# DLRM tower with two CIN layers: the fourth and fifth casts of f1 placed after banks 0 and 1, and their low parts made back to back on GpSimd

**Profile.** The page is one execution under the profiler, slowest core; times in us unless marked ns, Lnnn a source line. Parts: engine busy times, 40 slices in busy tenths (PEclk is TensorE's granted clock), DMA queues, the critical chain, the costliest instruction groups (busy, mean ns, idle before and its releaser), DMA issues.

```text
span 239.2 us, 3891 instructions; the slowest of 8 cores (235.2 to 239.2 us)
## 1 busy us (share of the span) xinstructions
PE 231.7 (97%) x1031; PEld 184.1 (77%) x1031; DVE 212.8 (89%) x590; ACT 201.1 (84%) x685; POOL 154.2 (64%) x117
## 2 busy tenths in 40 slices
PE   7959998999999999999999999999999999999996
PEld 5857775878877877788878887788778887888785
DVE  2549899989999999989998999989998999779981
ACT  3348999699979997999889997999799988988851
POOL 4714779371699557892798369863748165987950
PEclk9999999999999999999999999999999999999999
DMA  5456957958929399549936695939981355780000
GB/s 113 100 112 160 262 124 138 281 136 197 242 34 183 78 217 194 114 95 226 219 75 129 112 266 112 178 72 203 214 162 37 68 89 108 181 207 0 3 0 0
DMA packets 19727, 32.53 MB, mean 136 GB/s; under 512 B 3001, under 2 KB 9658, under 8 KB 19706
## 3 DMA queue, kind: packets, MB, share of 16 engines
q0 software_dynamic: 7856, 15.21, 36.5%
q1 hardware_dynamic: 11706, 16.50, 24.8%
q10 hardware_dynamic: 144, 0.59, 0.9%
HBM read 16.69 MB, written 0.92 MB: 74 GB/s over the span
## 4 chain that ended last, share of the span: by engine, by line
PE 85%; DVE 7%; DMA 2%; another core or an unknown queue 2%; issue 2%; ACT 1%; DVEq 0%; ACTq 0%
PE ring L918 24%; PE ring L920 23%; PE ring L919 23%; PE acc L890 3%; PE acc L896 3%; PE acc L891 2%; DVE acc_dve L703 2%; DMA w_raw<-in_w 2%; DVE prod L646 2%; DVE lo L652 1%; PE ring L1031 1%; DVE f1l L786 1%; DMA rows_sb<-in_rows 1%; PE acc L900 1%
## 5 line engine op out<-in xcount | busy, mean ns | idle before, releaser
L703 DVE SCALAR_TENSOR_TENSOR acc_dve<-ring,ecol,acc_dve 128x128 f32<-128x128 f32 x392 | 107.2, 340 | 4.9 <-ACT acc_pool L540 3.3
L918 PE MATMUL ring<-f1l,c0h 128*128 128x512 f32 x256 | 102.5, 400 | 0.8 <-DVE c0l L678 0.7
L920 PE MATMUL ring<-f1h,c0l 128*128 128x512 f32 x256 | 100.9, 394 | 0.0
L919 PE MATMUL ring<-f1h,c0h 128*128 128x512 f32 x256 | 100.8, 394 | 0.0
L540 ACT ACTIVATE scaled_t<-ring,ecol 128x128 f32<-128x128 f32 x318 | 92.5, 419 | 9.8 <-PE ring L920 7.7
L918 PEld LDWEIGHTS ring<-f1l,c0h 128*128 128x128 f32 x256 | 48.2, 188 | 15.5 <-DVE c0l L678 1.6
L920 PEld LDWEIGHTS ring<-f1h,c0l 128*128 128x128 f32 x256 | 48.1, 188 | 11.2
L919 PEld LDWEIGHTS ring<-f1h,c0h 128*128 128x128 f32 x256 | 48.2, 188 | 10.4
L388 POOL DMA_DIRECT2D acc_pool<-scaled_t x30 | 31.3, 1054 | 26.7 <-ACT scaled_t L540 25.7
L356 POOL DMA_INDIRECT emb<-in_table,table_row x32 | 35.9, 1123 | 7.8 <-issue 7.4
L540 ACT ACTIVATE acc_pool<-ring,ecol 128x128 f32<-128x128 f32 x112 | 37.0, 410 | 0.0
(11 more groups left out here) (119 smaller groups left out, 235.5 us busy)
## 6 DMA issues: line engine op xcount, KB each, us to landing
acc_pool<-scaled_t POOLq DMA_DIRECT2D x18, 512.0 KB, 5.8
eshift<-scratch SPq DMA_DIRECT2D x28, 256.0 KB
acc_pool<-scaled_t POOLq DMA_DIRECT2D x12, 256.0 KB, 7.1
e<-scratch SPq DMA_DIRECT2D x42, 64.0 KB
w_raw<-in_w SPq DMA_DIRECT2D x8, 256.0 KB, 4.1
e<-scratch SPq DMA_DIRECT2D x7, 256.0 KB
acc_pool<-w_raw POOLq DMA_DIRECT2D x3, 512.0 KB
scratch<-emb SPq DMA_DIRECT2D x14, 64.0 KB
```

The lines of the kernel that those rows point to most:

```text
L703: nc.vector.scalar_tensor_tensor(out=acc, in0=t, scalar=e, in1=acc, op0=ALU.mult, op1=ALU.add).then_inc(mac_done, 1)
L918: pe.matmul(o, ch, f1l[:, h:h + HPB], start=True, stop=False)
L919: pe.matmul(o, ch, f1h[:, h:h + HPB], start=False, stop=False)
L920: pe.matmul(o, cl, f1h[:, h:h + HPB], start=False, stop=True).then_inc(filled, 1)
```

**Old kernel.**

| what | value |
|---|---|
| median of 3 runs | 241.0 us (240.75 to 241.56) |
| the profiled execution | 241.23 us |
| span of its slowest core (core 1) | 239.2 us |
| cores of die 0 / die 1 | 236.9 to 239.2 / 235.2 to 235.7 us |
| busy of the span: PE, DVE, ACT, POOL | 97%, 89%, 84%, 64% |
| PE, DVE, ACT busy in 20 to 30 us (10 us) | 9.46, 9.24, 9.16 us |
| PE, DVE, ACT busy in 30 to 40 us (10 us) | 9.29, 10.00, 10.00 us |
| PE, DVE, ACT busy in 50 to 60 us (10 us) | 10.00, 9.16, 9.94 us |
| mean granted TensorE clock of core 1 | 1.000 of full speed |

**Task.**

```python
def _cin_forward(inputs, filters):          # inputs: (1024, 32 fields, 32)
    x0 = inputs
    prev = inputs
    outs = []
    for W in filters:                       # filter_0 (1, 32*32, 128), filter_1 (1, 32*128, 128)
        z = jnp.einsum('bhd,bmd->bhmd', x0, prev)
        b, h, m, d = z.shape
        z = z.reshape(b, h * m, d)
        cur = jnp.einsum('bpd,pn->bnd', z, W[0])
        cur = jax.nn.relu(cur)
        prev = cur
        outs.append(cur)
    result = jnp.concatenate(outs, axis=1)
    return jnp.sum(result, axis=-1)

e = jnp.stack([tbl_0[ids[:, 0]], ..., tbl_31[ids[:, 31]]], axis=1)
z = _cin_forward(e, (L0_rec_filter_0, L0_rec_filter_1))
h = jnp.concatenate([z.reshape(z.shape[0], -1), dense_ctx], axis=1)
h = jnp.maximum(h @ W_top1 + b_top1, 0.0)
h = jnp.maximum(h @ W_top2 + b_top2, 0.0)
y = h @ W_top3
```

**Change tried.** The cast of group 3 moves from behind bank 1 to behind bank 0 (ahead of the cast of chunk 0's second half, `round_c0(1)`), the cast of group 4 from behind bank 4 to behind bank 1. GpSimd makes the low parts of both after the second gather of chunk 2, where before one stood after the second and one after the third gather. A constant `F1_NEXT` names the end of the loads that chunk 1's spread issues; with its value of 5 the loads are issued as before.

```diff
-F1_EARLY = 4
+F1_EARLY, F1_NEXT = 4, 5
 F1_POOL = (3, 4)
-F1_AT = {3: 1, 4: 4, 5: 12, 6: 14, 7: 19}
+F1_AT = {3: 0, 4: 1, 5: 12, 6: 14, 7: 19}
...
                 if c == 1:
-                    load_f1(F1_EARLY)
+                    for n in range(F1_EARLY, F1_NEXT):
+                        load_f1(n)
...
                 if c == 1:
-                    for n in range(F1_EARLY + 1, GROUPS1):
+                    for n in range(F1_NEXT, GROUPS1):
                         load_f1(n)
...
             for j in range(GATHERS):
                 gather(2, j)
-                if j > 0 and j <= len(F1_POOL):
-                    low_f1(F1_POOL[j - 1])
+                if j == 1:
+                    for n in F1_POOL:
+                        low_f1(n)
```

**Effect.** The kernel needs nearly the same time, 0.39% less.

The changed kernel takes 240.09 us in the median of 16 executions, against 240.97 us for the kernel before: a ratio of 0.9961 (95% interval 0.9948 to 0.9975), so 0.94 us less (0.60 to 1.25). A few executions take about a tenth longer, with a lower granted TensorE clock on one die (one of these 16: 267.28 us, at 0.82 to 0.89 of full speed there), and ratios leave them out. The profiled execution took 239.67 us.

A forecast was written before the change was run, and what follows sets the result against it. TensorE, without idle time from 50 us on, was taken as the bound; of its earlier 1.48 us of waits for DVE, DVE's 1.28 us would win about 1.25 us, giving 239.75 us. Predicted 239.8 us, range 239.2 to 240.7 us.

The forecast's parts named there:

- DVE is the late engine from 30 to 40 us: In 30 to 40 us DVE is busy without a break and TensorE waits for it, because one product took 1.95 us.
- it would be 1.28 us earlier behind it: After chunk 1's first product, taking 0.67 instead of 1.95 us, DVE comes 1.28 us earlier in all that follows.
- ScalarE has room for the cast of group 3: The cast, some 0.6 us, goes into the 0.84 us in which ScalarE waited for TensorE, so ScalarE pays nothing.
- the gathers, now closer to the product, held it up: Slower case: gathers at 28.2 to 30.6 us make DVE's product end 0.5 us later, 241.5 us; chance of slower 0.05.
- a shift of TensorE before 50 us reaches the end: From 50 us on TensorE has no idle time, so time won earlier shows in the kernel's end.
- The sum: TensorE waited 1.48 us for DVE, DVE comes 1.28 us sooner, so the gain is about 1.25 us: 239.75 us.
- the two waits named: TensorE's waits for DVE: 1.07 us for the low part of chunk 1's first product, 0.41 us for one of f1.
- on all cores alike: The gain of about 1.25 us, to 239.75 us, was to come equally on every core.

**Why the prediction was right.**

**The forecast and the time.** The forecast was 239.8 us, within 239.2 to 240.7 us, by a gain of 1.25 us. Measured are 240.09 us and a gain of 0.94 us (0.60 to 1.25).

**The main cause.** The change makes the kernel faster because DVE's first product of chunk 1 no longer waits for a GpSimd instruction. Before, the product took 1.95 us beside GpSimd's low part of f1's group 4; after, it takes 0.68 us. On the late-starting cores, which end last, the transpose that closes chunk 0 on TensorE comes 27.4 us after the first fill instead of 28.7 us. The whole kernel went from 240.97 to 240.09 us, a ratio of 0.9961 (0.9948 to 0.9975).

**That it is this, and not ScalarE's earlier casts as such, is shown from both sides.** The kernel before, with nothing but a wait that starts GpSimd's low part 0.05 us later, so that the product goes first, has the product at 0.68 us and its transpose at 27.5 us, and took 239.49 us against 241.08 us on the same chip, a ratio of 0.9926 (0.9903 to 0.9949; of these 1.6 us, 0.2 us lie outside the cores' spans). The kernel with the early casts, but with the low part started just ahead of the product, has the product at 1.75 us and its transpose at 28.5 us, and took 240.68 us, a ratio of 0.9980 (0.9960 to 1.0000); here the trace decides, as the interval reaches both no gain and nearly the gain of the change. The casts matter through the start of the low part: with them early and GpSimd's order as before, the low part begins at 7.54 us and the product takes 0.90 us. So one wait in the kernel before would have brought what the change brings, without moving a cast or a gather.

**How the two instructions meet.** Six placements of the low part of group 4, in us after the first fill, on late-starting cores:

| kernel | low part begins, took | product begins, took |
|---|---|---|
| before | 8.60, 1.30 | 8.51, 1.95 |
| low part held to just ahead of the product | 8.40, 1.29 | 8.49, 1.75 |
| new GpSimd order, old casts | 7.81, 1.29 | 8.51, 1.14 |
| early casts, GpSimd's order as before | 7.54, 1.30 | 8.51, 0.90 |
| kernel before, low part held to just behind the product's start | 8.66, 1.67 | 8.49, 0.68 |
| changed kernel | over at 7.66 | 8.49, 0.68 |

Where GpSimd goes first, the product ends 0.55 to 0.56 us after the low part does: nearly all of its 0.67 us stands behind it. Where DVE goes first, it loses nothing and the low part ends 1.16 us after the product. They don't share, they take turns. The Trainium skill states this in "SBUF — State Buffer", section "SBUF: two separate sides": DVE and GpSimd have one pair of ports in common, an exclusive lock that a DVE instruction with two SBUF inputs needs against a GpSimd instruction that reads SBUF, and whichever starts first has it for the whole instruction. The traces agree: the product reads two SBUF tiles and is held up; DVE's scaling steps read a PSUM bank, one SBUF tile and a column of scales, and eight of them take 2.15 us beside the two low parts of the changed kernel as they did before.

**Step by step.** The forecast said that DVE is the late engine from 30 to 40 us because of that one product, and that it would be 1.28 us earlier behind it: measured on the late cores, it begins bank 8 at 9.10 instead of 10.38 us after the first fill, 1.28 us. It said that ScalarE has room for the cast of group 3 in an idle time of 0.84 us: the cast takes 0.63 us there and 0.30 us of idle time are left. It said that it would be slower if the gathers, now closer to the product, held it up: the third gather overlaps the product from 28.40 to 28.69 us and the product takes 0.68 us. It said that a shift of TensorE before 50 us reaches the end: on the slowest core the span from the transpose to the end is 190.3 us in the changed kernel and 190.2 us before.

**Where steps missed.** Two did, in opposite senses and small. The sum took its bound from two waits of TensorE for DVE, 1.07 us for a low part of the products and 0.41 us for a low part of f1. The first went to nothing at that place, but the second is still 0.42 us in the changed kernel: what was won beside the 1.07 us was a wait of 0.48 us for a bank of the ring and part of one of 0.34 us for the next low part, which the sum left out. The shift came out at 1.29 to 1.31 us all the same, because DVE's own 1.28 us set it. That the two waits named gave room enough for 1.28 us was luck, since part of the idle time that went lay elsewhere.

The other is "on all cores alike". On cores that begin chunk 0 two to three microseconds early, DVE can come to the products before their rows have landed: on one such core it now waits 1.21 us for them and its transpose comes 29.41 us after the first fill instead of 28.72. The kernel before had such a core too (a wait of 0.72 us, transpose at 29.84 us), so the traces of one execution each don't tell how much of this the change adds. Such a core mostly has room, since it ends last only when its loads are very late; one did in the kernel with the load of f1's group 4 issued with the first four (2.17 us of wait, first fill at 16.55 us, and the slowest of all with 237.9 us). The time of a kernel is that of its slowest core, so a floor of this kind can take something off a gain that the late cores have in full. It can hardly be the difference between 1.3 us in the trace and 0.94 us in the times: in 14 of the 15 executions compared, the changed kernel's slowest core is on the die of the late cores, and in one it is a core of the other die (238.6 us). That difference stays open; the interval of the gain, 0.60 to 1.25 us, nearly reaches the trace's number.

**What to carry to other kernels.**

When one instruction of DVE takes twice or three times what its like take elsewhere, look at what GpSimd does in the same microseconds: two instructions that both work in SBUF may be taking turns, and the later one pays its own time and the rest of the other's. The cure is where they stand: put GpSimd's element work beside DVE instructions that read PSUM, or let the critical engine's instruction go first, by a wait if need be. To learn whether such a placing is the cause, start the suspected instruction a little earlier and a little later with everything else as it is, and read from the trace who went first before reading the time.

Ask first whether the engine is late at that place. The same meeting stands in the later chunks of both kernels: DVE of core 1 in the kernel before takes 1.75 us for a low part whose like takes 0.68 us at 43.62 us, beside GpSimd's sums.

```profile
65.05 2.71 POOL L397 TENSOR_TENSOR acc_pool<-acc_pool,acc_dve 128x1024 f32<-128x1024 f32 x1 [1.53 <-DVE acc_pool L716]
```

```profile
66.56 1.75 DVE L672 TENSOR_TENSOR x<-p,x 32x512 fp32r<-32x512 f32 x1
```

TensorE is busy 20.00 us of the 20 us from 60 to 80 us there, so freeing this instruction would be expected to win nothing (not tried). And look ahead of the stretch that is being worked on: the two latest cores of the changed kernel stand still for 2.5 and 2.6 us between 11 and 15.5 us, at a wait whose end the trace doesn't explain, and that is more than this change won.

**What was not expected of the hardware.**

The recorded starts alone don't tell who goes first. In the kernel before, GpSimd's low part is recorded 0.09 us after the product's start (8.60 against 8.51 us after the first fill) and still went first; at 0.17 us after it (8.66 against 8.49 us) DVE went first. The durations tell: 1.95 and 1.30 us in one case, 0.68 and 1.67 us in the other. A difference of 0.05 us in one start was worth 1.2 us on all that follows.
